# Butterfly weights folded by GpSimd inside the second mixture stage, the butterfly stage as a shifted stream, and value products two steps behind the keys

**Trace summary.** The page is one execution under the profiler, slowest core; times in us unless marked ns, Lnnn a source line. Parts: engine busy times, 40 slices in busy tenths (PEclk is TensorE's granted clock), DMA queues, the critical chain, the costliest instruction groups (busy, mean ns, idle before and its releaser), DMA issues. The chain is left out here.

```text
span 2623.4 us, 50722 instructions
## 1 busy us (share of the span) xinstructions
PE 2095.3 (80%) x20612; PEld 1661.2 (63%) x20612; DVE 1481.0 (56%) x3570; ACT 815.6 (31%) x1312; POOL 645.6 (25%) x821
## 2 busy tenths in 40 slices
PE   4788786899977998869999793196887877668887
PEld 2565564788865666658888573064666655456776
DVE  3545644555544444546667476824899998333333
ACT  0333333322222333332222220022344444243443
POOL 0444443111011221111212134501444434100000
PEclk7989988999988999979999886597689998779999
DMA  4000000000010000000000101321000000000000
GB/s 126 6 17 18 34 14 28 2 1 1 1 45 30 16 20 34 18 25 1 1 1 1 45 1 65 96 80 48 5 10 18 18 26 18 21 25 24 13 24 20
DMA packets 34601, 65.36 MB, mean 25 GB/s; under 512 B 5312, under 2 KB 10955, under 8 KB 33358
## 3 DMA queue, kind: packets, MB, share of 16 engines
q1 hardware_dynamic: 20942, 43.39, 4.8%
q10 hardware_dynamic: 13440, 18.88, 2.0%
HBM read 22.41 MB, written 2.10 MB: 9 GB/s over the span
## 5 line engine op out<-in xcount | busy, mean ns | idle before, releaser
L1189 DVE TENSOR_REDUCE a_smax<-bank 128x2 f32<-128x320 f32 (+2 forms) x512 | 232.5, 518 | 237.8 <-PE bank L926 237.8
L542 DVE TENSOR_TENSOR m_hid<-m_silu,bank 128x512 f32<-128x512 f32 x256 | 176.0, 688 | 235.5 <-PE bank L375 171.1
L441 ACT ACTIVATE m_silu<-bank 128x512 f32<-128x512 f32 x256 | 153.3, 599 | 434.4 <-PE bank L375 434.4
L1078 ACT ACTIVATE a_prob<-bank 128x768 f32<-128x768 f32 (+1 forms) x256 | 179.9, 755 | 348.3 <-PE bank L961 348.2
L384 PEld LDWEIGHTS bank<-wide,m_hid 128*128 128x128 f32 x2048 | 265.4, 191 | 19.0 <-DVE m_hid L542 1.2
L384 PE MATMUL bank<-wide,m_hid 128*128 128x128 f32 x2048 | 270.9, 275 | 0.3 <-DVE m_hid L542 0.2
L373 PE MATMUL bank<-m_x_hi,m_w_hi 128*128 128x512 f32 x512 | 223.2, 436 | 8.7 <-DVE m_w_lo L533 8.7
L374 PE MATMUL bank<-m_x_lo,m_w_hi 128*128 128x512 f32 x512 | 202.2, 395 | 0.0
L375 PE MATMUL bank<-m_x_hi,m_w_lo 128*128 128x512 f32 x512 | 201.6, 394 | 0.0
L955 PE MATMUL bank<-a_qf,a_kz 32*128 32x160 f32 (+2 forms) x2048 | 132.4, 348 | 66.5 <-DVE a_smax L1189 62.4
L1428 POOL TENSOR_TENSOR a_corner<-a_corner,a_csum 128x1024 f32<-128x1024 f32 x64 | 123.6, 1932 | 249.2 <-DVE a_csum L1841 249.2
(11 more groups left out here) (393 smaller groups left out, 4386.1 us busy)
## 6 DMA issues: line engine op xcount, KB each, us to landing
xg<-x_feat SPq DMA_DIRECT2D x40, 256.0 KB, 2.4
xr<-x_tok SPq DMA_DIRECT2D x40, 256.0 KB, 2.4
x_tok<-xn ACTq DMA_DIRECT2D x32, 256.0 KB, 2.4
x_feat<-xnf ACTq DMA_DIRECT2D x32, 256.0 KB, 2.5
wide<-in_m_w SPq DMA_DIRECT2D x6, 1024.0 KB, 6.8
f_wst<-in_f_up SPq DMA_DIRECT2D x9, 512.0 KB, 4.0
f_wst<-in_f_down SPq DMA_DIRECT2D x9, 512.0 KB, 4.9
wide<-in_f_h SPq DMA_DIRECT2D x2, 1024.0 KB, 7.6
```

What stands on the lines that cost most here:

```text
L441: act.activation(silu[:, k % 2, :], bank[:, UP1 + k % 2, :], ACT.Silu).then_inc(silu_done, 1)
L542: dve.tensor_tensor(hid[:, k % 2, :], silu[:, k % 2, :], bank[:, UP3 + k % 2, :], ALU.mult).then_inc(hid_done, 1)
L1078: act.activation(prob[:, pair % 4, :, 0:nk], bank[:, b:b + 2, 0:nk], ACT.Exp).then_inc(expd, 1)
L1189: last = dve.tensor_reduce(smax[:, s, qt, h:h + 5:4], bank[:, b:b + 2, c:c + keys], AX_X, ALU.max)
```

**Old kernel.**

- median of 3 runs: 2616.26 us (2607.69 to 2620.06)
- the profiled execution, its own time: 2625.17 us, span 2623.4 us, mean granted clock 0.897
- PE busy: 2095.3 us (80%)
- PEld busy: 1661.2 us (63%)
- DVE busy: 1481.0 us (56%)
- ACT busy: 815.6 us (31%)
- POOL busy: 645.6 us (25%)

**Computes.**

```python
# attention of layers 0 and 1 (16 heads of 8; causal or banded)
attn = softmax(where(mask, scores, -inf))
out = einsum('bhqk,bhkd->bhqd', attn, Vh)

# mixture of layer 1: 8 experts, the two best of each token
scores = einsum('btd,ed->bte', x, gate_w)
topk_probs = softmax(top_k(scores, 2))
hidden = silu(h1) * h2
y = sum(total_probs[..., None] * expert_out, axis=-2)

# feed-forward of layer 2
def butterfly(y, weights, dim):
    for stage in range(9):
        s = 2 ** stage
        a, b = y.reshape(..., nb, 2, s) halves
        w = weights[stage].reshape(nb, s, 2, 2)
        na = w[..., 0, 0] * a + w[..., 0, 1] * b
        nb2 = w[..., 1, 0] * a + w[..., 1, 1] * b
        y = stack([na, nb2])
h = x @ W_exp + b_exp
h = gelu(butterfly(h, up_weights, 512) + up_bias)
h = butterfly(h, down_weights, 512)
y = h @ W_con + b_con + down_bias
x = layernorm(x + y)
```

**Change tried.** The nine fold stages leave the butterfly phase. A new class holds their buffers; its loads are issued by the sync engine in the second mixture phase, and its products and sums, of the matrices and of the bias row, are GpSimd instructions placed between that phase's norm roots and gate powers, one stage to a group and the ninth at the end. The butterfly phase begins with the transposes of the folded rows and matrix, and its stream is shifted: up products of group n, down products of n - 1, transposes of n - 2. It reads and writes x in SBUF directly, has a PSUM bank for each of the four up products and two each for down products and transposes, and its output bias is added to x by GpSimd. In the flow attention the value products of a quad are issued two steps behind its key scores, ahead of the key scores of the step, with six probability buffers, and ScalarE's copy of the finished sum moves with them.

```diff
@@ moe @@
+        if folded is not None:
+            folded.open(ctx)
...
+                if folded is not None:
+                    folded.load(sp)
...
                 gate_powers(0)
+                if folded is not None:
+                    folded.begin(pool)
+                    folded.matrices(pool, 0)
                 for g in range(groups):
                     if g:
                         norm_root(g - 1)
+                    if folded is not None:
+                        folded.rows(pool, g)
                     if g + 1 < groups:
                         gate_powers(g + 1)
+                    if folded is not None:
+                        folded.matrices(pool, g + 1)
+                if folded is not None:
+                    folded.rows(pool, groups)
                 norm_root(groups - 1)
+                if folded is not None:
+                    folded.finish(pool)
@@ flow_attention @@
+    place_of = lambda n, pair: 2 * ((4 * n + pair // 2) % 3) + pair % 2
...
     def weighed_of(n, step):
-        seq, quad = (n - 2, step + 2) if step < 2 else (n - 1, step - 2)
+        seq, quad = (n - 2, step + 1) if step < 3 else (n - 1, 0)
         return (seq, quad) if is_seq(seq) else None
...
-        prob = sb("prob", [P, 4, 2, 384])
+        prob = sb("prob", [P, 6, 2, 384])
...
                 for n, step in sections:
                     if is_seq(n):
                         query_scores(n, step)
+                    if weighed_of(n, step):
+                        weigh(*weighed_of(n, step))
                     if step == 1 and is_seq(n - 1):
...
                         turn(turn_at[n, step])
-                    if weighed_of(n, step):
-                        weigh(*weighed_of(n, step))
                     if step == 0 and is_seq(n - 3):
...
                     act.wait_ge(k_made, 8 * n + pair + 1)
-                    if 4 * n + pair // 2 >= 2:
-                        act.wait_ge(pv_done, 4 * n + pair // 2 - 1)
-                    act.activation(prob[:, pair % 4, :, 0:nk], bank[:, b:b + 2, 0:nk], ACT.Exp).then_inc(expd, 1)
+                    if 4 * n + pair // 2 >= 3:
+                        act.wait_ge(pv_done, 4 * n + pair // 2 - 2)
+                    act.activation(prob[:, place_of(n, pair), :, 0:nk], bank[:, b:b + 2, 0:nk], ACT.Exp).then_inc(expd, 1)
...
                     if step == 1 and is_seq(n - 1):
                         shift_copy(n - 1)
+                    if step == 2 and is_seq(n - 2):
+                        weighed_out(n - 2)
                     if keys_of(n, step):
...
                     if step == 1 and is_seq(n - 1):
                         near_exps(n - 1)
-                    if step == 1 and is_seq(n - 2):
-                        weighed_out(n - 2)
@@ new class @@
+class ButterflyWeights:
+    STAGES = 9
+    WIDTH = 4 * P
+    def __init__(self, core, ctx, w, D):
+        sb = lambda n, s: core.sbuf(ctx, "fold_" + n, s)
+        self.core, self.w, self.D = core, w, D
+        self.both = sb("both", [P, 2, 2, self.WIDTH])
+        self.row = sb("row", [1, 2, self.WIDTH])
+        self.ybias = sb("ybias", [1, P])
+    def open(self, ctx):
+        core = self.core
+        sem = lambda n: core.sem(ctx, "fold_" + n)
+        self.wst = core.sbuf(ctx, "fold_wst", [P, 2, 2, 2 * self.WIDTH])
+        self.tmp = core.sbuf(ctx, "fold_tmp", [P, 2, 2, 2, self.WIDTH // 2])
+        self.rtmp = core.sbuf(ctx, "fold_rtmp", [1, 4, self.WIDTH // 2])
+        self.w_in = [sem("w_in0"), sem("w_in1")]
+        self.begun, self.products, self.stage_done = sem("begun"), sem("products"), sem("stage_done")
+        self.row_products, self.row_done = sem("row_products"), sem("row_done")
+    def load(self, sp):
+        for n in range(self.STAGES):
+            if n >= 2:
+                sp.wait_ge(self.w_in[n % 2], 32 * (n // 2))
+                sp.wait_ge(self.stage_done, n - 1)
+                sp.wait_ge(self.row_done, n - 1)
+            sp.dma_start(self.wst[:, n % 2, 0, :],
+                         self.D["f2_up"][n:n + 1, :].to_broadcast([P, 2 * self.WIDTH])).then_inc(self.w_in[n % 2], 16)
+            k = self.STAGES - 1 - n
+            sp.dma_start(self.wst[:, n % 2, 1, :],
+                         self.D["f2_down"][k:k + 1, :].to_broadcast([P, 2 * self.WIDTH])).then_inc(self.w_in[n % 2], 16)
+    def begin(self, pool):
+        pool.tensor_copy(self.row[:, 0, :], self.w["f2_bexp"][:])
+        pool.tensor_copy(self.both[:, 0, 0, :], self.w["f2_wexp"][:])
+        pool.tensor_copy(self.both[:, 0, 1, :], self.w["f2_wcon"][:])
+        pool.tensor_tensor(self.ybias[:], self.w["f2_bcon"][:], self.w["f2_downb"][:], ALU.add).then_inc(self.begun, 1)
+    def rows(self, pool, n):
+        s = 2 ** n
+        pool.wait_ge(self.w_in[n % 2], 32 * (n // 2 + 1))
+        if n:
+            pool.wait_ge(self.row_done, n)
+        else:
+            pool.wait_ge(self.begun, 1)
+        y = self.row[:, n % 2].rearrange("p (b t s) -> p b t s", t=2, s=s)
+        o = self.row[:, (n + 1) % 2].rearrange("p (b t s) -> p b t s", t=2, s=s)
+        m = self.wst[0:1, n % 2, 0].rearrange("p (b s i j) -> p b s i j", s=s, i=2, j=2)
+        v = lambda k: self.rtmp[:, k].rearrange("p (b s) -> p b s", s=s)
+        for i in range(2):
+            for j in range(2):
+                last = pool.tensor_tensor(v(2 * i + j), m[:, :, :, i, j], y[:, :, j, :], ALU.mult)
+        last.then_inc(self.row_products, 1)
+        pool.wait_ge(self.row_products, n + 1)
+        for i in range(2):
+            last = pool.tensor_tensor(o[:, :, i, :], v(2 * i), v(2 * i + 1), ALU.add)
+        last.then_inc(self.row_done, 1)
+    def matrices(self, pool, n):
+        pool.wait_ge(self.w_in[n % 2], 32 * (n // 2 + 1))
+        if n:
+            pool.wait_ge(self.stage_done, n)
+        else:
+            pool.wait_ge(self.begun, 1)
+        sides = tuple(enumerate((2 ** n, 2 ** (self.STAGES - 1 - n))))
+        for side, s in sides:
+            y = self.both[:, n % 2, side].rearrange("p (b t s) -> p b t s", t=2, s=s)
+            m = self.wst[:, n % 2, side].rearrange("p (b s i j) -> p b s i j", s=s, i=2, j=2)
+            for i in range(2):
+                for j in range(2):
+                    k = (i, j) if side == 0 else (j, i)
+                    last = pool.tensor_tensor(self.tmp[:, side, i, j].rearrange("p (b s) -> p b s", s=s),
+                                              m[:, :, :, k[0], k[1]], y[:, :, j, :], ALU.mult)
+        last.then_inc(self.products, 1)
+        pool.wait_ge(self.products, n + 1)
+        for side, s in sides:
+            o = self.both[:, (n + 1) % 2, side].rearrange("p (b t s) -> p b t s", t=2, s=s)
+            for i in range(2):
+                v = lambda j: self.tmp[:, side, i, j].rearrange("p (b s) -> p b s", s=s)
+                last = pool.tensor_tensor(o[:, :, i, :], v(0), v(1), ALU.add)
+        last.then_inc(self.stage_done, 1)
+    def finish(self, pool):
+        pool.wait_ge(self.row_done, self.STAGES)
+        pool.tensor_tensor(self.row[:, 0, :], self.row[:, self.STAGES % 2, :], self.w["f2_upb"][:], ALU.add)
@@ butterfly_ffn, the new streams @@
+                def output_bias(g):
+                    pool.tensor_tensor(tokens(g), tokens(g), ob[:].unsqueeze(1).to_broadcast([P, TILES, P]),
+                                       ALU.add).then_inc(biased, 1)
+                def norm_root(g):
+                    pool.wait_ge(norm_stats, g + 1)
+                    if g:
+                        pool.wait_ge(norm_done, g)
+                    pool.tensor_tensor(core.var_eps[:], core.meanvar[:, :, 1], core.eps[:], ALU.add).then_inc(norm_eps, 1)
+                    pool.wait_ge(norm_eps, g + 1)
+                    pool.tensor_tensor(core.rstd[:], core.var_eps[:], core.minus_half[:], ALU.pow).then_inc(norm_rstd, 1)
+                pool.wait_ge(ob_made, 1)
+                output_bias(0)
+                for g in range(groups):
+                    if g + 1 < groups:
+                        output_bias(g + 1)
+                    norm_root(g)
...
+                def up(g):
+                    for f in range(F):
+                        if g:
+                            pe.wait_ge(gelu_done, (g - 1) * F + f + 1)
+                        pe.matmul(bank[:, UP + f, :], wup[:, f * P:(f + 1) * P], feat(g), start=True,
+                                  stop=True).then_inc(up_done, 1)
+                def down(g):
+                    pe.wait_ge(gelu_done, (g + 1) * F)
+                    if g >= 2:
+                        pe.wait_ge(summed, g - 1)
+                    for t in range(TILES):
+                        for f in range(F):
+                            last = pe.matmul(bank[:, DOWN + g % 2, t * P:(t + 1) * P], hid[:, g % 2, f, t * P:(t + 1) * P],
+                                             wdown[:, f, :], start=(t == 0 and f == 0), stop=(f == F - 1), skip_group_check=True)
+                    last.then_inc(y_done, 1)
+                def turn(g):
```

(131 more changed lines are left out.)

56 lines of the change are left out of this document (13 added, 43 removed).

**Outcome.** New time over old: 0.954, so faster.

The changed kernel took 2496.17 us (median of 4 runs, 2490.32 to 2498.91), the kernel before 2616.34 us: a ratio of 0.954, 95% interval 0.952 to 0.957. The profiled executions have spans of 2623.4 and 2497.2 us; that of the kernel before took 2625.17 us, 8.8 above its median, so differences between the two traces come out some 6 us larger than the one between the medians.

The account below looks back on a forecast made before the run. The prediction took VectorE to bound the weight fold and TensorE the second mixture stage. Its terms summed as 2616 - 105 + 20 - 8 = 2523 us; it forecast 2520 us, range 2485 to 2560.

Parts of the forecast that it names:

- main term: Butterfly stage: removing the 89 us weight fold, with a prelude of transposes and copies estimated at 5 us, gives about -84 us.
- Three smaller ones: The shifted butterfly stream with its tail (-17 and -4 us), the mixture stage's VectorE price (+20), the value products (-8).
- the 19 foreseen: Second mixture stage: 18 GpSimd instructions of about 1.05 us a fold step, some 19 us in each 41 us group.
- The stream's term: Butterfly stage: the shifted stream takes 9.2 us a group instead of 11.3, -17 us, and -4 for the tail.
- The tail without stores: End of the butterfly stream: -4 us for a tail without stores.
- The mixture stage's price: Second mixture stage: SBUF-only VectorE operations stretch beside GpSimd's products; 2.5 us a group charged to TensorE, +20 us.
- The rival by which the kernel would have ended at about 2630 us: Mixture stage: PSUM-reading VectorE work slows twofold and becomes the limit, adding about 110 us; slower was given 0.02.
- The value products: Flow attention: weight loads wait 10.9 us for masking, 6.3 for exponentials; a step more of distance gets back about 8.

**Why the prediction was right in its total and missed the sizes of its parts.**

The forecast was 2520 us, about 96 us off the 2616; measured were 2496 us, 120 off, inside the range of 2485 to 2560. The main term came out as forecast. Three smaller ones missed by 9 to 13 us each, all to the same side, so nothing cancelled, but the range was wide enough for them; one of the three had the right sign for a wrong reason. The parts below are from traces and add up to some 6 us more than the medians.

**Main cause: the fold left the critical path.** Before, TensorE stood while VectorE multiplied nine butterfly stages into the weights. With the fold moved to GpSimd and the old stream kept, the butterfly stage took 105.7 us instead of 191.5. That is 85.8 us, where the prediction took 84. In most of the second mixture stage the fold's work on GpSimd cost no time: for 260 us on end, all but the first 20 and the last 51 of the stage, TensorE was busy without a gap. GpSimd needed 15.0 us more for each of the nine fold steps (its busy time in the stage rose from 54.20 to 189.07 us), less than the 19 foreseen from instructions that had run beside VectorE's fold.

**The stream's term was mis-sized: -21 forecast, -33.5 measured** (105.7 to 72.2 us). The prediction gave a group of the stream 9.2 us instead of 11.3; it takes 7.44, so eight groups gained 30.7 us and not 17. The tail without stores, forecast at -4, is left with 2.8. The step that failed is the reading of "what is left of TensorE's work" off the old durations: TensorE was busy 10.36 of a group's 11.28 us before, and that looked as if the work left was 9. But in the old trace a bias matmul of one row stood behind every four down products and broke them up. Four such matmuls put back into each group of the new stream cost 2.39 us a group, 0.60 us each, against 0.22 us for a down product of 128 rows: 0.41 us from its own start to the next product's, and 0.19 by which the four products behind it were slower than in the unbroken stream. A table of busy times hides that, as all of it counts as busy; the starts of neighbouring matmuls show it. The rest of the group's 3.84 us is 0.92 of idle time and 0.54 by which the four up products became shorter (3.97 to 3.43). The Trainium skill says, in "TensorE: Matmul & The Clock Gate", section "Why this matters for your kernels", that one matmul of 32 rows takes as long as one of 128; in this stream, where the two kinds alternate, the one-row matmul took 0.41 us from its start to the next one's and the full one 0.22, so here the measurement decides. Whether the one row or the change between the two kinds costs the time, no run tells.

**The mixture stage's price was over-sized and in another place: +20 forecast, +11.0 measured.** The prediction charged every group 2.5 us for VectorE work stretched by GpSimd. VectorE was stretched as foreseen: a norm scaling took 872 ns in the median of six groups instead of 342, and with the one long wait below removed VectorE's busy time in the stage was still 17.5 us above that of before, 2.2 a group. The step that failed is to charge that to TensorE: TensorE lost nothing there, because VectorE was busy about 30 of 40 us and kept its slack. The price came in one place. In the last group no gate powers stand between the fold's steps, GpSimd issued its products without a break, and four norm scalings took 9.86 us instead of 1.1, until GpSimd's eight products were through. TensorE's transposes waited 6.08 us, and its granted clock was 0.70 in the 5 us behind the wait, after 1.00 ahead of it. One wait on GpSimd that lets the scalings go first brought the stage from 330.8 to 322.5 us and the kernel from 2496.17 to 2485.83. Of the other 2.7 us, 2.1 are in that trace longer waits of TensorE at the stage's two ends, 1.4 us instead of 0.2 for VectorE's product in the first group and 6.0 instead of 5.1 for the last norm; no run took these away. The trace of the kernel before had a sign of such a wait: of the norm scalings in layer 3 that the prediction took for stretched beside a GpSimd product, one took 2.01 us, beside a product of 1.93, and the shortest 0.25.

The rival by which the kernel would have ended at about 2630 us, all PSUM-reading VectorE work slowed twofold, did not happen: the gate multiply took 687 ns before and 685 after, the expert sums 343 and 341. Its own figure was too high as well: VectorE's 25.2 us in 40, all doubled, are 50.5, which over eight groups is 84 us above TensorE's 40 and not 110, so that this way would have ended at about 2523 + 84 = 2607 us. The Trainium skill says in "GPSIMD Engine Reference", section "Specifications", that GpSimd shares its SBUF interfaces with VectorE and that they contend where a VectorE instruction has two SBUF inputs or runs in a two-port mode; the trace agrees, with 872 against 342 ns for a scaling from SBUF and no change for the work from PSUM; in which mode the scaling ran, no trace shows. The Trainium skill says in "Trainium Architecture — The Big Picture", section "What this means for kernel authors", that this port pair of the two engines is an exclusive lock and not a split of bandwidth; the 7.53 us of one scaling, ending with GpSimd's run of products, agree with that.

**The value products: -8 forecast, about -18 measured, for another reason; that the sign was right is luck.** The prediction looked at 17.2 us of waits before the value products, for GpSimd's masking and for the exponentials, and expected half of it back. The step that failed is that reading: most of these were waits of weight loads, and the matmuls themselves stood 3.1 us there, and 1.5 after. With only the attention put back to that of before, the changed kernel took 2514.71 us, 18.5 more. But the gain lay in the banded attention (378.1 to 359.2 us), which has no masking by GpSimd, and the wait for masking in the causal one stayed, 10.9 before and 10.2 us after with weight loads counted in. What went was a wait in front of the key scores, 27.5 us in the middle of the banded stage, for VectorE's maxima of the query scores: the value products now stand between the two and fill it. With that order and no added distance the banded stage took 368.0 us, and all but its end ran as in the full change; the other 9 us are the tail, where TensorE then waited 7.2 us for ScalarE's exponentials and copy, which the distance hides. Without the distance the causal attention was 15 us longer, with 25.7 us of waits for the masking. So the order earns, and the distance is what lets the order be had; the prediction saw only the distance.

**Why the causal attention gained nothing in the trace is only partly settled.** TensorE's idle time there fell by about 16 us (432.8 - 325.8 to 433.4 - 342.7), its busy time rose as much for the same instructions, and its granted clock was 0.86 instead of 0.89. The new order filled the wait for the maxima here too (62.4 us before, 25.5 after, in the middle of the stage), while 14.3 us of waits for the exponentials appeared ahead of the query scores. In another trace of the same order of work the clock was 0.90 and the stage 422.1 us. So stage and clock moved together by 11 us; that the closer work brings the lower clock is likely, as three of four traces have it, but not shown. Taking an eighth of TensorE's work out of the stage, the masks of its query scores, shortened it to 410.9 us, half of what the work had taken, and so doesn't tell whether TensorE's work at its clock or the chain over VectorE, ScalarE and GpSimd holds it.

**What to carry to other kernels.**

Preparation that stands on the critical path, and needs nothing of the stage before it, can go to an engine that is idle there; ask then where it runs without a gap, and let the other engine's short work that hangs on a shared path go first. Size what is left of a stage by the distance between the starts of neighbouring matmuls, not by old busy times, and take one-row bias matmuls out of a stream where the bias can be added elsewhere. When work is moved in an in-order queue, look at every wait that it can fill at its new place, and not only at the one that it leaves.

**What the runs showed of the hardware.**

- A matmul of one row and 128 columns cost 0.60 us in a stream whose full ones of 128 rows take 0.22 us each: 0.41 us of its own, and 0.19 by which the four full ones behind it were slower.
- A VectorE scaling from SBUF that met eight GpSimd products in a row waited until their run had ended: 7.53 us for one of 0.34. Where the fold's instructions of the bias row alone ran beside them, the scalings took 0.66 to 1.04 us.
- The same causal attention took 422.1 to 433.4 us at granted clocks of 0.90 to 0.86, in four kernels that differ only behind it.
